# The last of 32 sequences through dense expert pairs instead of routed blocks, in a mixture-of-experts layer

## The chip, the core and the metric

The kernel runs on one core of a Trainium2 chip. The metric is the device time of one execution in microseconds (us). Five engines of the core work on it, each with its own program: TensorE (PE in the profile), VectorE (DVE), ScalarE (ACT), GpSimd (POOL) and SyncE (SP), which issues most of the DMA transfers. The engines wait for one another through semaphores.

## The reference

Input are 32 sequences of 512 byte tokens. In four steps each gets its output `h` of 512x128 (all in float32):

```
h = concat(emb_2[id2], emb_3[id3], emb_4[id4]) @ proj_w.T + proj_b     # hashed n-grams of the tokens
h = h + linear_attention_with_decay(layernorm(h))
x = layernorm(h)
scores = x @ w_gate.T                                # 64 experts
top_vals, top_idx = top_k(scores, 6)
comb[t, top_idx] = softmax(top_vals)                 # 0 for the other 58 experts
routed = sum over e: comb[:, e] * ((silu(x @ w1[e].T) * (x @ w3[e].T)) @ w2[e])     # inner size 64
shared = (silu(x @ w_sg.T) * (x @ w_su.T)) @ w_sd.T                                 # inner size 256
h = h + routed + shared
```

## The kernel before, in words

A sequence of 512 tokens is handled as four chunks of 128. The work is laid out in rounds `t`, each cut into 8 slots; every engine's program is the same list of rounds and slots, written out at build time. In round `t`, `first_half(t)` computes the embedding and attention of sequence `t`, and `second_half(t - 1)` the second layer norm, the shared expert, the top six of the scores and the mixing weights `comb` of sequence `t - 1`.

The routed experts are not computed on whole sequences. Each token is copied six times, once for each of its experts, into rows of a DRAM buffer `x_dram` that are grouped by expert in blocks of 128. POOL does that in `send(s)` (line 488): 24 indirect scatters for a sequence, 4 chunks x 6 experts (line 497), after DVE has worked out the row numbers `idx` (`lay_out`, `find_places`, `find_weights`). The sequences are gathered in groups (`GROUPS`, 4, 8, 8, 8 and 4 of them), each with its own rows; a group of n sequences has room for the blocks that it can need at most, in quads of 4 blocks: 40, 64, 64, 64, 40 quads, 272 in all.

A quad is loaded by SP (`load_quad`, line 390: its 512 rows and the weights of its four blocks' experts, each fetched by an owner number read from a register), turned by PE (line 910), copied by ACT (544), raised by PE to gate and linear part (1045), multiplied by ACT and DVE (548, 879), lowered by PE (1055), copied by ACT (558) and stored by SP to `y_dram` (416). Then POOL gathers a sequence's results back in `fetch(s, c)` (line 500): 24 indirect gathers (line 508) into a ring of 8 chunks, `y_got`. Each chunk waits until the sums of the chunk 8 before it are done (`s_sum_chunk`, line 506). DVE adds the six rows with their weights (`add_up`, line 862), and SP stores the sum. POOL also gathers the embeddings, 12 transfers a sequence (`embed`, line 476, transfer at 484).

The order is set by the planner `rounds()` (line 62). It gives each round the sequence to send (`dispatch`, two rounds behind its first half), the quads, and the sequence to fetch (`combine`, once all quads of its group are done in earlier rounds). A round has up to 6 quads, or 11 when there is a fetch, and 5 from round 34 on (`quads_in`, line 55). In round `t` POOL embeds, then sends, then fetches; DVE adds up in round `t + 1` what was fetched in round `t`, one chunk in each odd slot, before that slot's quads. Before the change there are 52 rounds with work: quads in rounds 7 to 45, except 14; the last send in round 33; fetches in rounds 14 to 17 and 24 to 51, so that rounds 46 to 51 have only a fetch each.

The functions and places that the change touches: the constants and `rounds()`; in SP's program the loop over slots; in ACT's, DVE's and PE's programs `second_half` and the loop over slots.

## Time and profile before

| | us |
|---|---|
| median of 3 runs | 2481.24 |
| lowest and highest of them | 2478.87, 2483.46 |
| the profiled execution | 2483.45 |
| its span, first to last instruction | 2481.7 |

The profile is of one execution. Its time is 1.75 us longer than its span. Engine names in it are those above; PEld is TensorE's loading of weights, which runs beside its matmuls, and SPq is SyncE issuing DMA transfers. A matmul in float32 of PE has two records. "PEclk" is the granted TensorE clock as a share of 2.4 GHz; it is at one of two levels at a time, 1.2 or 2.4 GHz, so that 0.50 in a stretch means the lower level throughout. "DMA" is the mean busy share of the core's 16 DMA engines. "x" is a count. "issue", where a wait is named, is time in which the engine waited for nothing that the profile shows. The mean granted clock of the span is 0.768.

### The profile page before, as it was taken

How to read it: one execution, taken by the hardware profiler on the slowest of the kernel's cores; microseconds unless marked ns; L12 is line 12 of the kernel's file. 1: busy time of each engine (PE TensorE's matmuls, PEld its weight loads, DVE VectorE, ACT ScalarE, POOL GpSimd, SP SyncE). 2: the span in 40 equal slices, each digit the busy share in tenths (PEclk: the TensorE clock that was granted, in tenths of full speed). 3: DMA queues.
4: the chain of work that ended last, by engine and by line, in shares of the span. 5: the costliest groups of instructions: out<-in, count | busy, mean ns of one | idle time of the engine just before them, and what ended most of it. 6: DMA issues, size and time to landing. Idle time of an engine off the chain costs nothing.

```text
span 2481.7 us, 42864 instructions
## 1 busy us (share of the span) xinstructions
PE 1469.6 (59%) x11377; PEld 1165.6 (47%) x11377; DVE 1372.1 (55%) x6253; ACT 704.3 (28%) x1474; POOL 1854.9 (75%) x1940
## 2 busy tenths in 40 slices
PE   4555566777667766677777776556665555554000
PEld 3444455555545555555566565445544444443000
DVE  5567666666666556666656666566653333333222
ACT  1111233343223333333333333223332222222000
POOL 6777777767677777777777777777777777777776
PEclk8777788888778777788888887778887766776555
DMA  6974336656537776666678887747888888887222
GB/s 234 395 262 146 98 113 184 193 171 177 166 96 224 223 215 172 188 181 180 181 222 244 235 229 227 211 122 233 235 250 255 252 244 242 245 248 211 70 73 61
DMA packets 570883, 490.53 MB, mean 198 GB/s; under 512 B 59793, under 2 KB 527506, under 8 KB 570642
## 3 DMA queue, kind: packets, MB, share of 16 engines
q1 hardware_dynamic: 509202, 361.85, 48.1%
q0 software_dynamic: 61440, 125.95, 18.3%
q8 instruction: 92, 1.51, 0.3%
q14 instruction: 149, 1.22, 0.2%
HBM read 298.81 MB, written 188.74 MB: 196 GB/s over the span
## 4 chain that ended last, share of the span: by engine, by line
POOL 35%; PE 20%; DVE 16%; issue 15%; DMA 5%; SPq 5%; DVEq 3%; ACT 1%; POOLq 0%
POOL y_got L508 18%; POOL x_dram L497 11%; POOL gath L484 5%; DMA x_rows<-x_dram 4%; PE ps_u L1045 4%; PE ps_b L948 3%; SPq L406 2%; PE ps_y L1055 2%; PE ps_x L910 2%; PE ps_e L1011 2%; DVE xn L704 2%; SPq L402 1%; PE ps_a L973 1%; DVE spent L858 1%; DVE stats L682 1%
## 5 line engine op out<-in xcount | busy, mean ns | idle before, releaser
L497 POOL DMA_INDIRECT x_dram<-xn,idx x768 | 752.3, 980 | 259.6 <-issue 232.0
L508 POOL DMA_INDIRECT y_got<-y_dram,idx x768 | 728.8, 949 | 234.1 <-issue 232.9
L1045 PE MATMUL ps_u<-x_cols,w_exp 128*64 128x128 f32 x4352 | 393.8, 338 | 146.2 <-DVE hid L879 144.3
L484 POOL DMA_INDIRECT gath<-emb,ids x384 | 367.6, 957 | 118.2 <-issue 115.7
L1045 PEld LDWEIGHTS ps_u<-x_cols,w_exp 128*64 128x64 f32 x4352 | 312.6, 172 | 207.5 <-issue 203.5
L870 DVE SCALAR_TENSOR_TENSOR acc<-y_got,weight,acc 128x128 f32<-128x128 f32 x768 | 270.9, 353 | 227.9 <-DMA y_got<-y_dram,idx 168.4
L910 PE MATMUL ps_x<-ident,x_rows 128*128 128x128 f32 x1088 | 210.5, 326 | 271.0 <-DMA x_rows<-x_dram 270.5
L879 DVE TENSOR_TENSOR hid<-gated,ps_u 128x256 f32<-128x256 f32 x272 | 113.4, 417 | 394.2 <-ACT gated L548 393.8
L910 PEld LDWEIGHTS ps_x<-ident,x_rows 128*128 128x128 f32 x1088 | 151.6, 167 | 339.5 <-DMA x_rows<-x_dram 297.2
L544 ACT ACTIVATE x_cols<-ps_x 128x512 f32<-128x512 f32 x272 | 162.1, 596 | 406.2 <-PE ps_x L910 404.2
L1055 PE MATMUL ps_y<-w_exp,hid 64*128 64x128 f32 x2176 | 242.2, 352 | 0.8 <-ACT y_rows L558 0.8
L558 ACT ACTIVATE y_rows<-ps_y 128x256 f32<-128x256 f32 x544 | 179.0, 381 | 114.2 <-PE ps_y L1055 110.2
L1055 PEld LDWEIGHTS ps_y<-w_exp,hid 64*128 64x128 f32 x2176 | 181.3, 233 | 64.2 <-issue 63.0
L548 ACT ACTIVATE gated<-ps_u 128x256 f32<-128x256 f32 x272 | 104.3, 384 | 347.9 <-PE ps_u L1045 344.3
L858 DVE SCALAR_TENSOR_TENSOR spent<-place,comb 128x64 f16<-128x64 f32 x768 | 168.7, 280 | 0.0
L910 PE MATMUL ps_d<-ident,xn 128*128 128x128 f32 x128 | 31.9, 397 | 164.7 <-DVE xn L704 164.7
L948 PE MATMUL ps_b<-proj,emb_t 128*128 128x128 f32 x768 | 115.9, 319 | 0.9 <-DVE emb_t L712 0.9
L751 DVE TENSOR_TENSOR s_hid_t<-s_gate_t,ps_e 128x512 f32<-128x512 f32 x64 | 43.9, 686 | 127.4 <-PE ps_e L1011 127.4
L948 PEld LDWEIGHTS ps_b<-proj,emb_t 128*128 128x128 f32 x768 | 111.5, 233 | 5.5 <-issue 3.0
L973 PE MATMUL ps_a<-scores,xn 128*128 128x128 f32 x256 | 67.3, 354 | 73.2 <-DVE scores L732 73.2
L910 PEld LDWEIGHTS ps_d<-ident,xn 128*128 128x128 f32 x128 | 22.0, 205 | 170.6 <-DVE xn L704 170.4
L910 PE MATMUL ps_a<-ident,xn 128*128 128x128 f32 x128 | 32.8, 405 | 116.6 <-DVE xn L704 116.6
(165 smaller groups left out, 2179.3 us busy)
## 6 DMA issues: line engine op xcount, KB each, us to landing
w_exp<-experts SPq DMA_DIRECT2D x1088, 128.0 KB
x_rows<-x_dram SPq DMA_DIRECT2D x272, 256.0 KB
y_dram<-y_rows SPq DMA_DIRECT2D x272, 256.0 KB
x_dram<-y_rows SPq DMA_DIRECT2D x12, 4096.0 KB, 27.9
x_dram<-xn,idx POOLq DMA_INDIRECT x768
y_got<-y_dram,idx POOLq DMA_INDIRECT x768
out<-res SPq DMA_DIRECT2D x32, 256.0 KB
acc<-out SPq DMA_DIRECT2D x32, 256.0 KB, 4.4
```

Of the source, the lines that this page charges most:

```text
L484: pool.indirect_dma_start(gath[:, s % GATH_RING, n, c, :], None, emb[n], bass.IndirectOffsetOnAxis(ap=ids[:, n, at:at + 1], axis=0)).then_ ...
L497: pool.indirect_dma_start(x_dram[g % BUFS], bass.IndirectOffsetOnAxis(ap=idx[:, s, c, k:k + 1], axis=0), xn2[:, s % XN_RING, c, :], None). ...
L508: pool.indirect_dma_start(y_got[:, r % YG_RING, k, :], None, y_dram[g % BUFS][0:QUADS[g] * QUAD * P, :], bass.IndirectOffsetOnAxis(ap=idx[ ...
L544: act.activation(x_cols[:, q % 2, :], ps_x[:, :], ACT.Copy).then_inc(s_xc, 1)
L558: act.activation(y_rows[:, q % Y_RING, h::2, :], ps_y[h][:, 0:PAIRS * P].rearrange("p (a d) -> p a d", a=PAIRS), ACT.Copy).then_inc(s_y, 1)
L858: dve.scalar_tensor_tensor(out=spent[:, c, k, :], in0=place[:, c, :], scalar=place8[:, c, k:k + 1], in1=comb[:, s % RANK_RING, c, :], op0= ...
L870: last = dve.scalar_tensor_tensor(out=part, in0=y_got[:, r % YG_RING, k, :], scalar=weight[:, s, c, k:k + 1], in1=part, op0=ALU.mult, op1= ...
L879: dve.tensor_tensor(hid[:, q % 2, :], gated[:, :], ps_u[:, PAIRS * P:2 * PAIRS * P], ALU.mult).then_inc(s_hid, 1)
L910: last = pe.transpose(chunk(dst, c), part, ident[:, :])
L948: last = pe.matmul(chunk(ps_b, c), emb_t[:, n, c * P:(c + 1) * P], proj[:, n, :], start=(n == 0), stop=(n == NGRAMS - 1))
L1045: last = pe.matmul(ps_u[above, at], w_exp[:, q % W_RING, j, half * INTER:(half + 1) * INTER], chunk(x_cols[:, q % 2, :], j), start=True, s ...
L1055: last = pe.matmul(chunk(ps_y[j % 2], j // 2), chunk(hid[above, q % 2, :], j // 2), w_exp[above, q % W_RING, j, P:2 * P], start=True, stop ...
```

## The change

The first 31 sequences (`ROUTED`) go on as before. The last one is no longer sent, laid out in blocks or fetched, and the last group has 3 sequences: 34 quads in place of 40, 266 in all. The planner's limit of 5 quads begins a round earlier, at round 33.

For the last sequence all 64 experts are computed on all 512 tokens, in 32 units; a unit is a pair of experts, whose two inner sizes of 64 fill the 128 rows of PE. For each unit PE multiplies the turned sequence `dense_x` by the pair's gate weights (into `ps_a`), ACT applies Silu, PE multiplies by the linear weights (into `ps_b`), DVE multiplies the two and then by `spread`, in which the mixing weights of the two experts stand for all 512 tokens, repeated over 64 partitions each; PE multiplies by the down weights and accumulates all 32 units in one PSUM bank (`ps_d`). The down matmul is issued two positions behind its unit. At the end ACT copies the sum, PE turns it, DVE adds what the shared expert left, and SP stores the result.

The mixing weights are 0 for experts that a token has not chosen. In round 32 PE turns `comb`, ACT copies it to `comb_t` (64 experts x 512), SP stores it to DRAM in round 33 and loads two rows of it for each unit into `spread`, which uses the memory of the embedding gathers, a ring of 12. Pair weights come from a new DRAM tensor, a ring of 8. Six units are loaded in round 33, slot 7; from then on each unit loads the one six ahead. Units may only be placed from round 34 on, none in a round with quads and up to 9 in one without.

In DVE's `second_half`, the running count `seen16` is left out for the last sequence, and a drain is added before the mixing weights are computed, for all sequences. For the last sequence PE's counting matmuls in slot 6 and DVE's `rank` are left out too. The rest of the second half is unchanged. The core of the diff:

```diff
-GROUPS = (4, 8, 8, 8, 4)
+DENSE = 1
+ROUTED = SEQS - DENSE
+EXPERT_PAIRS = EXPERTS // 2
+BATCH = 2
+GROUPS = (4, 8, 8, 8, 3)
...
+PAIR_RING, SPREAD_RING, UNIT_LEAD = 8, 12, 6
+UNITS_BESIDE, UNITS_ALONE = 0, 9
...
-    if t >= SEQS + 2:
+    if t >= ROUTED + 2:
...
+def unit_stream():
+    stream, ends = [], []
+    for first in range(0, DENSE, BATCH):
+        batch = range(first, min(first + BATCH, DENSE))
+        units = [("unit", d, p) for p in range(EXPERT_PAIRS) for d in batch]
+        stream += units[:2] + ends + units[2:]
+        ends = [("end", d, 0) for d in batch]
+    return stream + [("none", 0, 0)] * 2 + ends
...
+        u = []
+        if t >= SEQS + 2:
+            u = stream[next_u:next_u + (UNITS_BESIDE if q else UNITS_ALONE)]
...
+        dense_x = sb("dense_x", [P, DENSE, SEQ_LEN])
+        comb_t = sb("comb_t", [EXPERTS, SEQ_LEN])
+        w_pair = sb("w_pair", [P, PAIR_RING, 3 * P])
...
+        spread = gath[:, :, :, :, :].rearrange("p a n c d -> p (a n) (c d)")
+        silu, weighed, dense_t, dense_acc = s_gate_t, s_hid_t, emb_t, h2
...
+        def slot_units(t, slot):
+            n = len(units[t])
+            at = range(position0[t] + n * slot // SLOTS, position0[t] + n * (slot + 1) // SLOTS)
+            return [(i, stream[i], stream[i - 2] if i >= 2 else ("none", 0, 0)) for i in at]
...
+            def load_unit(n):
+                e = unit_of[n]
+                _, d, p = e
+                pair = pair_of(e)
+                if n == 0:
+                    sp.wait_ge(s_emb_ps, NGRAMS * SEQS)
+                if n == 0 or pair_of(unit_of[n - 1]) != pair:
+                    if pair >= PAIR_RING:
+                        sp.wait_ge(s_low_ps, units_through(pair - PAIR_RING))
+                    sp.dma_start(w_pair[:, pair % PAIR_RING, :], expert_pairs[p, :, :]).then_inc(s_w_pair[pair % PAIR_RING], 16)
+                if p == 0:
+                    sp.wait_ge(s_comb_store, 16 * (d + 1))
+                if n >= SPREAD_RING:
+                    sp.wait_ge(s_weighed, n - SPREAD_RING + 1)
+                sp.dma_start(spread[:, n % SPREAD_RING, :],
+                             comb_dram[d, 2 * p:2 * p + 2, :][:, None, :].to_broadcast([2, INTER, SEQ_LEN])
+                             ).then_inc(s_spread[n % SPREAD_RING], 16)
+            def dense_back(d):
+                s = ROUTED + d
+                sp.wait_ge(s_spill[s % RES_RING], 16 * (s // RES_RING + 1))
+                if d >= BATCH:
+                    sp.wait_ge(s_dense_out[d % BATCH], 16 * (d // BATCH))
+                sp.dma_start(dense_acc[:, d % BATCH, :, :], out[s, :, :, :]).then_inc(s_dense_back[d % BATCH], 16)
+            def dense_store(d):
+                sp.wait_ge(s_dense_sum, d + 1)
+                sp.dma_start(out[ROUTED + d, :, :, :], dense_acc[:, d % BATCH, :, :]).then_inc(s_dense_out[d % BATCH], 16)
...
+                    if t == SEQS + 1 and slot == SLOTS - 1:
+                        for n in range(UNIT_LEAD):
+                            load_unit(n)
+                    for i, e, _ in slot_units(t, slot):
+                        if e[0] == "unit" and unit_no[e] + UNIT_LEAD < len(unit_of):
+                            load_unit(unit_no[e] + UNIT_LEAD)
+                        if e[0] == "unit" and e[2] == EXPERT_PAIRS - PAIR_RING:
+                            dense_back(e[1])
+                        if e[0] == "end":
+                            dense_store(e[1])
...
+                    if slot == 0 and ROUTED <= t - 2 < SEQS:
+                        d = t - 2 - ROUTED
+                        sp.wait_ge(s_combt, d + 1)
+                        sp.dma_start(comb_dram[d, :, :], comb_t[:, :]).then_inc(s_comb_store, 16)
...
+            def unit_gate(e):
+                n = unit_no[e]
+                act.wait_ge(s_gate_ps, n + 1)
+                if n == 0:
+                    act.wait_ge(s_shid, SHARED * SEQS)
+                if n >= 2:
+                    act.wait_ge(s_weighed, n - 1)
+                act.activation(silu[:, n % 2, :], ps_a[:, :], ACT.Silu).then_inc(s_silu, 1)
+            def dense_out(e):
+                d = e[1]
+                act.wait_ge(s_low_ps, unit_no[e] + 1)
+                if d >= BATCH:
+                    act.wait_ge(s_end_ps, d - BATCH + 1)
+                act.activation(dense_t[:, d % BATCH, :], (ps_d, ps_e)[d % BATCH][:, :], ACT.Copy).then_inc(s_dense_t, 1)
...
+                        if slot == 6 and b >= ROUTED:
+                            d = b - ROUTED
+                            act.wait_ge(s_combt_ps, d + 1)
+                            if d:
+                                act.wait_ge(s_comb_store, 16 * d)
+                            act.activation(comb_t[:, :], ps_e[0:EXPERTS, :], ACT.Copy).then_inc(s_combt, 1)
...
+                    if s < ROUTED:
+                        dve.memset(seen16[:, 0, :], 0.0)
+                        for c in range(CHUNKS):
+                            dve.drain()
+                            last = dve.tensor_tensor(seen16[:, c + 1, :], seen16[:, c, :], mask16[:, c, :], ALU.add)
+                        last.then_inc(s_mask, 1)
                     dve.wait_ge(s_exp, s + 1)
+                    dve.drain()
...
+            def unit_hidden(e):
+                n = unit_no[e]
+                dve.wait_ge(s_silu, n + 1)
+                dve.wait_ge(s_lin_ps, n + 1)
+                dve.tensor_tensor(silu[:, n % 2, :], silu[:, n % 2, :], ps_b[:, :], ALU.mult).then_inc(s_product, 1)
+                dve.wait_ge(s_spread[n % SPREAD_RING], 16 * (n // SPREAD_RING + 1))
+                dve.drain()
+                dve.tensor_tensor(weighed[:, n % 2, :], silu[:, n % 2, :], spread[:, n % SPREAD_RING, :],
+                                  ALU.mult).then_inc(s_weighed, 1)
+            def dense_sum(d):
+                part = dense_acc[:, d % BATCH, :, :]
+                dve.wait_ge(s_dense_back[d % BATCH], 16 * (d // BATCH + 1))
+                dve.wait_ge(s_end_ps, d + 1)
+                dve.tensor_tensor(part, chunked(ps_a), part, ALU.add).then_inc(s_dense_sum, 1)
...
-                    if slot == SLOTS - 1 and 0 <= b < SEQS:
+                    if slot == SLOTS - 1 and 0 <= b < ROUTED:
                         lay_out(b)
+                    for _, e, low in slot_units(t, slot):
+                        if e[0] == "unit":
+                            unit_hidden(e)
+                        if e[0] == "end":
+                            dense_sum(e[1])
...
+                if slot == 6 and s >= ROUTED:
+                    pe.wait_ge(s_shid, SHARED * (s + 1))
+                    pe.wait_ge(s_comb, s - ROUTED + 1)
+                    for c in range(CHUNKS):
+                        last = pe.transpose(chunk(ps_e, c)[0:EXPERTS, :], comb[:, s % RANK_RING, c, :], ident[:, :])
+                    last.then_inc(s_combt_ps, 1)
...
+            def unit_raise(i, e, low):
+                if e[0] == "unit":
+                    n = unit_no[e]
+                    pair = pair_of(e)
+                    if n == 0:
+                        pe.wait_ge(s_h2, SEQS)
+                        pe.wait_ge(s_res, SEQS)
+                        pe.wait_ge(s_combt, DENSE)
+                    else:
+                        pe.wait_ge(s_silu, n)
+                    if ends_to(i):
+                        pe.wait_ge(s_dense_sum, ends_to(i))
+                    pe.wait_ge(s_w_pair[pair % PAIR_RING], 16 * (pair // PAIR_RING + 1))
+                    pe.matmul(ps_a[:, :], w_pair[:, pair % PAIR_RING, 0:P], dense_x[:, e[1], :],
+                              start=True, stop=True).then_inc(s_gate_ps, 1)
+                if low[0] == "unit":
+                    _, d, p = low
+                    m = unit_no[low]
+                    pe.wait_ge(s_weighed, m + 1)
+                    if p == 0 and d >= BATCH:
+                        pe.wait_ge(s_dense_t, d - BATCH + 1)
+                    pe.matmul((ps_d, ps_e)[d % BATCH][:, :], w_pair[:, pair_of(low) % PAIR_RING, 2 * P:3 * P], weighed[:, m % 2, :],
+                              start=(p == 0), stop=(p == EXPERT_PAIRS - 1)).then_inc(s_low_ps, 1)
+                if e[0] == "unit":
+                    if n:
+                        pe.wait_ge(s_product, n)
+                    pe.matmul(ps_b[:, :], w_pair[:, pair % PAIR_RING, P:2 * P], dense_x[:, e[1], :],
+                              start=True, stop=True).then_inc(s_lin_ps, 1)
+                if e[0] == "end":
+                    pe.wait_ge(s_dense_t, e[1] + 1)
+                    pe.wait_ge(s_silu, units_to(i))
+                    if ends_to(i):
+                        pe.wait_ge(s_dense_sum, ends_to(i))
+                    transposes(ps_a, [chunk(dense_t[:, e[1] % BATCH, :], c) for c in range(CHUNKS)], s_end_ps)
...
+        "expert_pairs": np.concatenate([
+            a["L0_ffn_w1"].reshape(EXPERT_PAIRS, 2 * INTER, P).transpose(0, 2, 1),
+            a["L0_ffn_w3"].reshape(EXPERT_PAIRS, 2 * INTER, P).transpose(0, 2, 1),
+            a["L0_ffn_w2"].reshape(EXPERT_PAIRS, 2 * INTER, P)], axis=2),
```

## Rows read from the trace of the kernel before

**Rows 1.** The page, busy time of each engine, share of the span, instructions.
```profile
PE 1469.6 (59%) x11377; PEld 1165.6 (47%) x11377; DVE 1372.1 (55%) x6253; ACT 704.3 (28%) x1474; POOL 1854.9 (75%) x1940
```

**Rows 2.** Waits of POOL: whom for, us in total, times, longest.
```profile
POOL y_got L508 <- issue: 232.9, 764, 0.3
POOL x_dram L497 <- issue: 232.0, 761, 0.3
POOL gath L484 <- issue: 115.7, 380, 0.3
POOL x_dram L497 <- DVE idx L854: 27.3, 6, 5.8
...
POOL y_got L508 <- DMA y_dram<-y_rows: 0.6, 2, 0.3
```

**Rows 3.** Timeline of all engines, the end.
```profile
2472.64 0.94 POOL L508 DMA_INDIRECT y_got<-y_dram,idx  x1 [0.31 <-issue]
2475.28 2.48 DVE L870 SCALAR_TENSOR_TENSOR acc<-y_got,weight,acc 128x128 f32<-128x128 f32 x6 [5.01 <-DMA y_got<-y_dram,idx]
2477.83 0.38 SPq L455 DMA_DIRECT2D out<-acc  x1
```

**Rows 4.** Timeline of POOL, round 33: start, duration; the last send's first scatter, next gather.
```profile
1871.69 1.00 POOL L497 DMA_INDIRECT x_dram<-xn,idx  x1 [0.30 <-issue]
...
1902.46 0.98 POOL L508 DMA_INDIRECT y_got<-y_dram,idx  x1 [0.30 <-issue]
```

**Rows 5.** The page, groups by line: busy us, mean ns, idle before.
```profile
L508 POOL DMA_INDIRECT y_got<-y_dram,idx x768 | 728.8, 949 | 234.1 <-issue 232.9
```

**Rows 6.** Table by stage: PE, PEld, DVE, ACT, POOL busy; PEclk, DMA share, GB/s.
```profile
1200.00:1400.00 200.00, 150.68 (x1257) 121.54 (x1257) 122.96 (x588) 74.44 (x160) 152.12 (x158) 0.82 0.76 220
...
1900.00:2280.00 380.00, 216.54 (x1820) 167.48 (x1816) 131.70 (x370) 106.12 (x261) 287.69 (x303) 0.72 0.87 246
...
2000.00:2100.00 100.00, 58.60 (x448) 45.35 (x448) 34.19 (x94) 26.14 (x64) 75.60 (x81) 0.64 0.85 240
2100.00:2200.00 100.00, 57.74 (x479) 44.71 (x480) 34.59 (x95) 27.52 (x68) 75.62 (x81) 0.74 0.86 244
...
2250.00:2300.00 50.00, 18.89 (x172) 14.68 (x172) 17.31 (x48) 9.89 (x25) 37.87 (x40) 0.67 0.68 190
2300.00:2350.00 50.00, 0.00 (x0) 0.00 (x0) 14.62 (x42) 0.00 (x0) 37.79 (x40) 0.50 0.28 69
```

**Rows 7.** Timeline of all engines in the last round with quads, round 45.
```profile
2266.75 0.65 SPq L397 DMA_DIRECT2D x_rows<-x_dram  x1
...
2269.28 2.48 DVE L870 SCALAR_TENSOR_TENSOR acc<-y_got,weight,acc 128x128 f32<-128x128 f32 x6
...
2270.07 0.94 POOL L508 DMA_INDIRECT y_got<-y_dram,idx  x1 [0.30 <-issue]
...
2279.18 0.66 ACT L558 ACTIVATE y_rows<-ps_y 128x256 f32<-128x256 f32 x2 [0.90 <-PE ps_y L1055]
```

**Rows 8.** Timelines: 128x512 matmuls at the full and the low clock, a Silu of 128x512.
```profile
1016.49 1.92 PE L1011 MATMUL ps_e<-xn_t,su 128*128 128x512 f32 x2
1018.20 0.85 PE L910 MATMUL ps_x<-ident,x_rows 128*128 128x128 f32 x4
...
1124.26 1.02 PE L1004 MATMUL ps_d<-xn_t,sg 128*128 128x512 f32 x2
1125.12 1.02 PE L1011 MATMUL ps_e<-xn_t,su 128*128 128x512 f32 x2
...
1345.72 0.60 ACT L590 ACTIVATE s_gate_t<-ps_d 128x512 f32<-128x512 f32 x1 [0.93 <-PE ps_d L1004]
```

**Rows 9.** Groups of DVE by line and shape: busy us, mean ns, idle before.
```profile
L751 DVE TENSOR_TENSOR s_hid_t<-s_gate_t,ps_e 128x512 f32<-128x512 f32 x64 | 43.9, 686 | 127.4 <-PE ps_e L1011 127.4
...
L697 DVE SCALAR_TENSOR_TENSOR root<-root,var_eps 128x4 f32<-128x4 f32 x192 | 32.4, 169 | 15.2 <-issue 0.8
...
L727 DVE TENSOR_TENSOR keyed_out<-keyed_t,powers 128x384 f32<-128x384 f32 x32 | 17.6, 550 | 0.0
```

More of the change, by code:

```diff
@@ L85, in rounds, with build @@
         combine.append(c)
+        units.append(u)
         t += 1
-    return dispatch, quads, combine
-def build(nc, x, emb, proj_t, rows, basis_t, coeff_t, wg_t, sg_t, su_t, sd_t, experts, x_dram, y_dram, out):
+    return dispatch, quads, combine, units
+def build(nc, x, emb, proj_t, rows, basis_t, coeff_t, wg_t, sg_t, su_t, sd_t, experts, expert_pairs, x_dram, y_dram, comb_dram, out):
     ctx = ExitStack()
@@ L307, in build @@
         s_out = [sem(f"s_out{b}") for b in range(ACC_RING)]
+        s_comb = sem("s_comb")
+        s_combt_ps = sem("s_combt_ps")
+        s_combt = sem("s_combt")
+        s_comb_store = sem("s_comb_store")
+        s_w_pair = [sem(f"s_w_pair{b}") for b in range(PAIR_RING)]
+        s_spread = [sem(f"s_spread{b}") for b in range(SPREAD_RING)]
+        s_gate_ps = sem("s_gate_ps")
+        s_silu = sem("s_silu")
+        s_lin_ps = sem("s_lin_ps")
+        s_product = sem("s_product")
+        s_weighed = sem("s_weighed")
+        s_low_ps = sem("s_low_ps")
+        s_dense_t = sem("s_dense_t")
+        s_end_ps = sem("s_end_ps")
+        s_dense_back = [sem(f"s_dense_back{b}") for b in range(BATCH)]
+        s_dense_sum = sem("s_dense_sum")
+        s_dense_out = [sem(f"s_dense_out{b}") for b in range(BATCH)]
         block = ctx.enter_context(nc.Block())
-        dispatch, quads, combine = rounds()
+        dispatch, quads, combine, units = rounds()
         ROUNDS = len(quads) + 3
@@ L315, in build @@
         combine += [[]] * 3
+        units += [[]] * 3
         last_quad = QUAD0[-1] - 1
@@ L347, in slot_ticks, with units_to, ends_to, pair_of @@
             return tick_plan[t][n * slot // SLOTS:n * (slot + 1) // SLOTS]
+        stream = unit_stream()
+        unit_no = {}
+        for e in stream:
+            if e[0] == "unit":
+                unit_no[e] = len(unit_no)
+        unit_of = list(unit_no)
+        position0 = [sum(len(units[k]) for k in range(t)) for t in range(ROUNDS)]
+        def slot_units(t, slot):
+            n = len(units[t])
+            at = range(position0[t] + n * slot // SLOTS, position0[t] + n * (slot + 1) // SLOTS)
+            return [(i, stream[i], stream[i - 2] if i >= 2 else ("none", 0, 0)) for i in at]
+        def units_to(i):
+            return sum(1 for e in stream[:i] if e[0] == "unit")
+        def ends_to(i):
+            return sum(1 for e in stream[:i] if e[0] == "end")
+        def pair_of(e):
+            return e[1] // BATCH * EXPERT_PAIRS + e[2]
+        def units_through(pair):
+            return sum(1 for e in unit_of if pair_of(e) <= pair)
+        def xt_of(s):
+            return xn2_t[:, :] if s < ROUTED else dense_x[:, s - ROUTED, :]
         def sent_all(engine, g):
@@ L996, in second_half @@
                     for c in range(CHUNKS):
-                        last = pe.matmul(ps_e[:, c * EXPERTS:(c + 1) * EXPERTS], chunk(xn2_t, c), wg[:, :],
+                        last = pe.matmul(ps_e[:, c * EXPERTS:(c + 1) * EXPERTS], chunk(xt_of(s), c), wg[:, :],
                                          start=True, stop=True)
@@ L1003, in second_half @@
                         pe.wait_ge(s_sgate, SHARED * s + m)
-                    pe.matmul(ps_d[:, :], chunk(sg, m), xn2_t[:, :], start=True, stop=True).then_inc(s_sgate_ps, 1)
+                    pe.matmul(ps_d[:, :], chunk(sg, m), xt_of(s), start=True, stop=True).then_inc(s_sgate_ps, 1)
                 if slot in (3, 4):
@@ L1010, in second_half @@
                         pe.wait_ge(s_logits, s + 1)
-                    pe.matmul(ps_e[:, :], chunk(su, m), xn2_t[:, :], start=True, stop=True).then_inc(s_slin_ps, 1)
+                    pe.matmul(ps_e[:, :], chunk(su, m), xt_of(s), start=True, stop=True).then_inc(s_slin_ps, 1)
                 if slot == 5:
@@ L1018, in second_half @@
                     last.then_inc(s_sdown_ps, 1)
-                if slot == 6:
+                if slot == 6 and s >= ROUTED:
[4 more added lines that the diff above has]
+                    last.then_inc(s_combt_ps, 1)
+                if slot == 6 and s < ROUTED:
                     if s == 0:
@@ L1065, in _ @@
                         second_half(b, slot)
+                    for i, e, low in slot_units(t, slot):
+                        unit_raise(i, e, low)
                     for q, u, y in slot_ticks(t, slot):
```

52 lines of the change are left out of this document (31 added, 21 removed).

## The prediction, made before the changed kernel was run

> **What bounds the kernel now.** I began with the page's busy shares [rows 1]: POOL leads with 1854.9 us of a span of 2481.7, and no other engine passes 60%. 75% doesn't look like a bound until one asks what the other 25% is, so the second view is POOL's own waits [rows 2]. There the reader is to see that nearly all idle time is "issue": 232.9 + 232.0 + 115.7 = 580.6 us, in 1905 pieces of 0.3 us, one in front of each indirect transfer. POOL's last transfer starts at 2472.64 [rows 3], so real waits come to 2472.64 - 1854.9 - 580.6 = 37 us in the whole execution, 27.3 of them for indices of DVE. POOL issues its 1920 indirect transfers (32 sequences x 60) practically end to end. The kernel's time is the number of indirect transfers times their pitch, and a piece behind the last.
>
> The pitch stands in POOL's timeline and in the groups by line. A send of one sequence is 24 scatters from 1871.69 to the first gather at 1902.46, so 30.8 us [rows 4]. The fetches take (728.8 + 234.1) / 768 = 1.254 us each, 30.1 us for a sequence [rows 5]. The third view, a table by stage, shows the end [rows 6]: from 2300 on PE and ACT do nothing, DVE only the sums, and POOL goes on at its pitch (40 gathers in 50 us). Those are the last fetches; the last round of quads ends at about 2279.8, when PE's last down-projection and its evacuation have passed [rows 7]. What follows the last gather is its landing, six sums of DVE, a store: 2472.64 to 2481.7 = 9.1 us [rows 3].
>
> Before 2280 DMA is the second limit (0.85 to 0.87 busy, 240 to 246 GB/s [rows 6]), though POOL never waits for it there: its waits on stores of y are 0.6 us in all [rows 2].
>
> **What the change removes.** One sequence is no longer sent or fetched. (1) 24 scatters, in a round in which POOL had both a send and a fetch: 30.8 us. (2) 24 gathers, and with them a whole round at the end: 30.1 us. Both lie on POOL, which has no gaps to put them into, so together **60.9 us**. (3) Six quads (272 to 266): by POOL's bound worth nothing; on PE and DMA they make room. I worked the planner's loop through: until round 32 nothing differs; rounds 33 to 45 have 5 quads and one fetch each (round 33 had 11 quads, a send and a fetch), and rounds 46 to 50 have one fetch each, where there were six such rounds. The 35 positions of the unit stream fall in rounds 46 to 49, as 9, 9, 9 and 8. Fewer DVE instructions (the places and weights of one sequence, 24 sums, one layout) are worth nothing, since they are hidden behind POOL.
>
> **What it adds.**
> - On POOL: nothing. No new instruction stands in its program.
> - On PE: 96 matmuls of 128x512 f32. Two such matmuls in a row at the full 2.4 GHz start 0.86 us apart (1124.26, 1125.12), and at 1.2 GHz the next instruction starts 1.71 us behind (1016.49 to 1018.20) [rows 8]. A unit is 3 x 0.86 = 2.6 us of PE, or 5.1.
> - On ACT: one Silu of 128x512 a unit, 0.60 us [rows 8], beside PE.
> - On DVE: two products of 128x512, the first out of PSUM 0.69 us, the second with both inputs in SBUF. That one isn't in the trace; between 0.55 (128x384, SBUF) and 0.69 (128x512, PSUM) I take 0.69 [rows 9]. So 1.4 us a unit. Queued among them are the sums that remain, 2.48 us for a chunk [rows 3], 4 a round: a round of DVE is 9 x 1.4 + 4 x 2.5 = 22.6 us, less than POOL's 30.1.
> - The order of waits is a pipeline: the gate matmul of a unit waits only for the previous Silu, the linear one for the previous product, the down matmul for the product of two units earlier. So at the full clock a unit costs PE's 2.6 us, and up to 1.1 more (2.48 x 4 / 9) if each chunk of sums blocks PE in full: **2.6 to 3.7 us**.
> - On SP and DMA: 64 loads, 192 + 256 KB a unit. Six units are loaded ahead, in round 33: 2.7 MB, at 246 GB/s 11 us of a stage that is near DMA's limit, in which 6 quads of 1 MB less are moved. 12 issues of at most 0.65 us [rows 7] lie behind two quads already asked for. Cost 0, with 11 us as the bound on when the quads end.
> - One drain of DVE in each sequence's slot 5. It can reach the time only where POOL waits for indices, 6 times; the drains between small DVE operations cost under 0.1 us (15.2 us idle before 192) [rows 9]: 0, at most 0.6. Transposing and storing the weights is one PE, one ACT and one DMA step in a round where POOL has a fetch to do: 0.
>
> **Does the cover hold?** The dense work must be done before POOL needs DVE again. A gather waits until the sums two sequences back have freed its buffer. POOL's last six gathers would start at 2472.64 - 60.9 - 5 x 1.25 = 2405.5. They need the last sums of the sequence three from the end, which stand on DVE behind 32 units (positions 0 to 31 of the stream). Units start when the quads end: 2279.8 - 30.8 = 2249. That leaves 156 us for 32 units, **4.9 us a unit**, or 4.5 with the 11 us of prefetch. At the full clock 2.6 to 3.7 fits with a quarter to spare. At the clock granted in the last stretches with quads (0.64 to 0.74, PE at 38 to 59% busy [rows 6]) it is 3.5 to 4.0, and 4.6 to 5.1 if the sums block PE in full: at the edge. A stretch mostly at 1.2 GHz doesn't fit.
> One wait of POOL comes nearer: fetch of sequence 20 needs quads up to 231, which were done in round 37 and now are in round 39, just before it. It is lowered in the third of that round's five steps, 12 us ahead at POOL's pace, 8 with a store's landing (2477.83 to 2481.7 [rows 3]), 3 us late with the prefetch's 11: cost 0, at most 3.
>
> **The sum.** The profiled execution took 2483.45 for a span of 2481.7. 2483.45 - 60.9 = 2422.6. That execution lies 2.2 us above the median of 2481.24, so I expect the median at 2420.4, and say **2421**.
>
> **The rivals.**
> 1. *The dense stretch at 1.2 GHz.* For: each quad stretch has whole groups at 1.2 GHz, and where PE was idle 0.50 stands [rows 6]. Against: PE has hardly a gap in this stretch, and in the busiest 200 us stretch (PE 150.68) the grant is 0.82. Price: 32 units x 5.1 to 6.2 = 163 to 198, so the sums are freed at 2412 to 2447 instead of 2405: 7 to 42 us later, 2428 to 2463, the lower end being the likelier since DVE's work then fits behind PE's.
> 2. *DVE holds POOL up.* If POOL can't work while DVE runs a product with both inputs in SBUF, 32 x 0.69 = 22 us come back: 2443. Against it in this trace: the sums also read both inputs from SBUF, and a gather that runs under them takes 0.94 us like any other (2270.07, under the sums of 2269.28 to 2271.76 [rows 7]). The Trainium skill ("SBUF — State Buffer", section "SBUF: two separate sides") speaks of this danger: it has DVE and GpSimd share a port pair under an exclusive lock, taken among others by a DVE op with two SBUF inputs against a GpSimd op that reads SBUF. By that rule the time is this rival's; the gathers under the sums don't show it.
> 3. *Slower: feeding the units.* Each weight load reads two DRAM rows of 2 KB, each 64 times. No row of the trace does that. If the reads spread like others, 256 KB take 1.0 us at 246 GB/s; if one row is served as by one of 16 engines, 17 us. It decides from the point where a unit takes over (2405.5 + 60.9 - 2249) / 32 = 6.8 us: above it the kernel is slower than before. At 17 us a unit it would end near 2249 + 544 + 18 = 2810. For: the many reads of one place. Against: 448 KB a unit at 3.7 us is 121 GB/s, beside 69 of the last stage [rows 6], while the stage before moves 246; and loads run six units ahead.
> 4. *It doesn't save what it says.* Only if some other engine set the time in rounds 33 to 45 would the send's 30.8 us stay (2451), and only if the end's round were hidden as well, all of it (2481). The waits of POOL speak against both [rows 2].
>
> The Trainium skill ("TensorE: Matmul & The Clock Gate", section "HAM oscillation — how this bites in real kernels") warns that PE gaps while loads are awaited throw the clock back to the low level, and so speaks for rival 1 if the units wait for sums or loads. By that rule the time would be 2428 and more.
>
> **How the numbers follow.** Forecast (POOL's pitch, cover holds) 0.76; rival 1 0.14; rival 2 0.03; rival 3 0.04; rival 4 0.03 (0.02 of it partial). A change under 0.2% (5 us) can't be told from none here. Faster: 0.76 + 0.14 + 0.03 + 0.02 = 0.95. Same 0.01 (rival 4 in full), slower 0.04 (rival 3). The low end is the forecast less the spread of the runs (2.4) and 2 us for a shorter tail: 2416. The high end takes in a few us at sequence 20, rival 2, and the likelier half of rival 1: 2446.
>
> **What the profile would show.** POOL: 1872 indirect transfers at 1.25 to 1.28 us, waits still about 37 us. PE busy in the last 150 us, with 192 records of 128x512 (two a matmul) at 592 ns. From the last quad to the last gather some 163 us; 9 us behind the last gather. Wrong would be: POOL waiting for DVE's sums in the last two fetches (rival 1 or 3; the units' pitch and clock tell which), gathers longer than 0.95 us there (rival 2), POOL waiting for y's stores at sequence 20, or DVE waiting for the weight loads.

## The result: slower, where faster was forecast

The changed kernel takes 2504.41 us (median of 4 runs, 2503.65 to 2511.33) against 2480.27 before (4 runs, 2478.87 to 2483.46). The ratio is 1.0102, with a 95% interval of 1.0081 to 1.0122: slower by 1%, where 2421 was forecast. The profiled execution has a span of 2502.1 us. Line numbers of the changed kernel differ from those of before: POOL's scatters are L625, its result gathers L636, its embedding gathers L612, DVE's sums L1029. SP loads a unit's expert weights at L510 (called pair loads below) and its mixing weights at L515; these stand in the memory of `gath`, so the profile calls them gath<-comb_dram.

The page, busy time by engine, and three of its rows of 40 slices (62.6 us each), as [rows 1] of before:

```profile
PE 1563.1 (62%) x11406; PEld 1188.5 (48%) x11406; DVE 1400.0 (56%) x6207; ACT 714.7 (29%) x1484; POOL 1811.2 (72%) x1892
...
PE   4554567777666765777777767557761555557553
...
POOL 6777777777677777777777777777777775777733
PEclk8777788888888877888888888678785777668776
```

POOL's busy time fell by 43.7 us, near the 46.3 that 48 transfers make (24 scatters of 0.980 us and 24 gathers of 0.949 on the mean). The saving was made, and then given back in waits. POOL's waits, as [rows 2]:

```profile
POOL y_got L636 <- issue: 224.3, 736, 0.3
POOL y_got L636 <- DVE acc L1029: 52.6, 7, 12.1
POOL x_dram L625 <- DVE idx L1013: 30.8, 7, 6.2
POOL y_got L636 <- DMA y_dram<-y_rows: 20.8, 1, 20.8
```

Two rows are new in size: 52.6 us for DVE's sums, where 0.6 stood, and one wait of 20.8 for a store of y, where all such waits were 0.6. They explain the miss nearly alone. The forecast has the last gather start at 2472.64 - 60.9 = 2411.7. It starts at 2489.0, 77.3 later. The growth of the waits for sums (52.0), for the store (20.2) and for indices (3.5), with 2.6 of POOL's own busy time, makes 78.3. The last piece, from the last gather to the end, grew from 9.1 to 13.1 us.

**The first hole, in round 33.** SP's timeline there (start, duration of the issue): six units are loaded ahead.

```profile
1886.76 0.63 SPq L510 DMA_DIRECT2D w_pair<-expert_pairs  x1
1887.43 0.71 SPq L515 DMA_DIRECT2D gath<-comb_dram  x1
...
1895.33 6.92 SPq L510 DMA_DIRECT2D w_pair<-expert_pairs  x1
...
1909.76 6.12 SPq L510 DMA_DIRECT2D w_pair<-expert_pairs  x1
...
1916.47 6.08 SPq L499 DMA_DIRECT2D y_dram<-y_rows  x1
```

The first four issues take 0.5 to 0.7 us. From the third unit on the issue of a pair load takes 5 to 7, and so does the store of y behind the last unit; the load of mixing weights right behind each pair load still takes 0.5 to 0.8. SP is held from 1886.8 to 1922.6, and it also issues the quads' loads. Table by stage (columns as in [rows 6]):

```profile
1900.00:1930.00 30.00, 0.00 (x0) 0.00 (x0) 0.00 (x0) 0.00 (x0) 22.69 (x24) 0.50 0.44 126
1930.00:1960.00 30.00, 17.11 (x140) 13.27 (x140) 10.28 (x29) 8.12 (x20) 22.71 (x24) 0.66 0.82 238
```

PE does nothing for 30 us while DMA is only 44% busy: it isn't bytes that are short. The quads are late by it when POOL comes to the fetch of sequence 20, and there it waits the 20.8 us.

**The second, in the dense stretch.** Timeline of two of its units:

```profile
2326.89 5.96 SPq L510 DMA_DIRECT2D w_pair<-expert_pairs  x1
...
2329.52 2.05 PE L1262 MATMUL ps_a<-dense_x,w_pair 128*128 128x512 f32 x2 [2.52 <-DMA w_pair<-expert_pairs]
...
2333.52 6.11 SPq L510 DMA_DIRECT2D w_pair<-expert_pairs  x1
...
2336.57 2.05 PE L1262 MATMUL ps_a<-dense_x,w_pair 128*128 128x512 f32 x2 [2.77 <-DMA w_pair<-expert_pairs]
```

Units come every 6.8 to 7 us, and what PE waits for is the pair load (62.9 us in 23 waits; DVE waits 29.1 us more for mixing weights). The line of the pair load (ns of an issue, min/median/max, and its time to landing) shows it slow in both:

```profile
L510 SPq DMA_DIRECT2D w_pair<-expert_pairs x32: 429/4359/6916, 1886.8 to 2454.1; - x32
...
DMA to landing us min/median/max: 3.2/14.7/17.6
```

A plain 192 KB, 128 partitions of 1.5 KB, needs 14.7 us to land. Meanwhile DMA is far from full:

```profile
2300.00:2350.00 50.00, 31.59 (x56) 12.02 (x56) 22.44 (x46) 5.38 (x9) 38.11 (x40) 0.86 0.43 125
2350.00:2400.00 50.00, 29.82 (x43) 10.71 (x44) 17.26 (x36) 4.18 (x7) 27.53 (x29) 0.74 0.38 116
```

From 2350 on POOL's ring of 8 chunks is full, and it advances only as DVE gets to its sums between late units (27.53 us busy of 50 instead of 38). The last dense unit passes DVE at 2471.3. That it ends so late shows in the last two of POOL's gathers that wait; behind the second of them twelve gathers remain, itself included:

```profile
2460.87 0.95 POOL L636 DMA_INDIRECT y_got<-y_dram,idx  x1 [5.94 <-DVE acc L1029]
...
2474.87 0.99 POOL L636 DMA_INDIRECT y_got<-y_dram,idx  x1 [6.80 <-DVE acc L1029]
```

### The profile page after: what moved, and what is told of

Same layout as the page of the kernel before. It is cut to its first block, busy times and chain, and to the rows that moved or that the text cites. A ratio compares the mean times of both kernels' runs of the same rounds, so it can differ in the third digit from the quotient of the medians.

```text
span 2502.1 us, 42863 instructions
## 1 busy us (share of the span) xinstructions
PE 1563.1 (62%) x11406; PEld 1188.5 (48%) x11406; DVE 1400.0 (56%) x6207; ACT 714.7 (29%) x1484; POOL 1811.2 (72%) x1892
## 4 chain that ended last, share of the span: by engine, by line
POOL 30%; PE 19%; DVE 14%; issue 13%; DMA 12%; SPq 9%; DVEq 3%; ACT 1%; POOLq 0%
POOL x_dram L625 15%; POOL y_got L636 8%; DMA x_rows<-x_dram 6%; POOL gath L612 6%; DMA w_pair<-expert_pairs 4%; PE ps_u L1234 4%; SPq L489 3%; PE ps_b L1128 2%; PE ps_y L1244 2%; PE ps_x L1090 2%; SPq L485 2%; SPq L510 2%; PE ps_e L1193 1%; DVE acc L1029 1%; DVE xn L859 1%
## 5 line engine op out<-in xcount | busy, mean ns | idle before, releaser
L636 POOL DMA_INDIRECT y_got<-y_dram,idx x744 | 710.2, 955 | 297.7 <-issue 224.3
L625 POOL DMA_INDIRECT x_dram<-xn,idx x744 | 727.9, 978 | 255.5 <-issue 224.7
L1234 PE MATMUL ps_u<-x_cols,w_exp 128*64 128x128 f32 x4256 | 381.8, 336 | 156.7 <-DVE hid L1054 156.4
L612 POOL DMA_INDIRECT gath<-emb,ids x384 | 366.9, 955 | 118.2 <-issue 116.3
L1234 PEld LDWEIGHTS ps_u<-x_cols,w_exp 128*64 128x64 f32 x4256 | 303.1, 170 | 216.4 <-issue 215.2
L1029 DVE SCALAR_TENSOR_TENSOR acc<-y_got,weight,acc 128x128 f32<-128x128 f32 x744 | 262.1, 352 | 102.5 <-DMA y_got<-y_dram,idx 42.5
L1244 PE MATMUL ps_y<-w_exp,hid 64*128 64x128 f32 x2128 | 233.8, 349 | 0.8 <-ACT y_rows L686 0.8
L1244 PEld LDWEIGHTS ps_y<-w_exp,hid 64*128 64x128 f32 x2128 | 174.6, 230 | 62.0 <-issue 60.9
L1017 DVE SCALAR_TENSOR_TENSOR spent<-place,comb 128x64 f16<-128x64 f32 x744 | 163.3, 280 | 0.0
L1128 PE MATMUL ps_b<-proj,emb_t 128*128 128x128 f32 x768 | 110.1, 308 | 1.8 <-DVE emb_t L867 1.8
L1128 PEld LDWEIGHTS ps_b<-proj,emb_t 128*128 128x128 f32 x768 | 105.7, 223 | 6.1 <-issue 4.6
```

What stands on the lines that cost most here:

```text
L612: pool.indirect_dma_start(gath[:, s % GATH_RING, n, c, :], None, emb[n], bass.IndirectOffsetOnAxis(ap=ids[:, n, at:at + 1], axis=0)).then_ ...
L625: pool.indirect_dma_start(x_dram[g % BUFS], bass.IndirectOffsetOnAxis(ap=idx[:, s, c, k:k + 1], axis=0), xn2[:, s % XN_RING, c, :], None). ...
L636: pool.indirect_dma_start(y_got[:, r % YG_RING, k, :], None, y_dram[g % BUFS][0:QUADS[g] * QUAD * P, :], bass.IndirectOffsetOnAxis(ap=idx[ ...
L1017: dve.scalar_tensor_tensor(out=spent[:, c, k, :], in0=place[:, c, :], scalar=place8[:, c, k:k + 1], in1=comb[:, s % RANK_RING, c, :], op0= ...
L1029: last = dve.scalar_tensor_tensor(out=part, in0=y_got[:, r % YG_RING, k, :], scalar=weight[:, s, c, k:k + 1], in1=part, op0=ALU.mult, op1= ...
L1128: last = pe.matmul(chunk(ps_b, c), emb_t[:, n, c * P:(c + 1) * P], proj[:, n, :], start=(n == 0), stop=(n == NGRAMS - 1))
```

## The experiments

The theories at this point. A: the mixing weights' load, of shape 2 x 64 x 512 on the DRAM side (two rows, each repeated for 64 partitions), is carried by two of the 16 DMA engines only, because its outermost size is 2. What SP issues behind it then queues on those two engines, and SP itself stands when their queues are full. B, the mechanism of the prediction's rival 3: many reads of one DRAM row are slow. C: the bytes of a unit are too many beside the gathers.

**e1: two loads, one for each expert.** The same rows are read as often, but the outermost size is 64.

```diff
-                sp.dma_start(spread[:, n % SPREAD_RING, :],
-                             comb_dram[d, 2 * p:2 * p + 2, :][:, None, :].to_broadcast([2, INTER, SEQ_LEN])
-                             ).then_inc(s_spread[n % SPREAD_RING], 16)
+                for half in range(2):
+                    sp.dma_start(spread[half * INTER:(half + 1) * INTER, n % SPREAD_RING, :],
+                                 comb_dram[d, 2 * p + half:2 * p + half + 1, :].to_broadcast([INTER, SEQ_LEN])
+                                 ).then_inc(s_spread[n % SPREAD_RING], 16)
```

(DVE's wait counts 32 for a unit instead of 16.)

> Each unit's 256 KB of mixing weights are loaded by two transfers, one for each expert (64 partitions, outer size 64), in place of one whose outer size is 2. Theory A (the single load runs on two of the 16 DMA engines, 128 KB on each, and what SP issues behind it queues on those two): weight loads land in about 5 us instead of 15, SP's issue of a pair load takes 0.4 to 0.7 us instead of 4.4, units take 2.6 to 3.7 us instead of 6.8, POOL waits under 40 us in all, and the time is 2421 (2416 to 2428). Theory B (64 reads of one DRAM row are slow on however many engines): nothing changes, 2504. Theory C (the sheer bytes, 448 KB a unit beside the gathers): nothing changes either.

Measured: 2428.53 us (2427.26 to 2429.76), ratio to before 0.978 (0.9764 to 0.9796). The line of the pair load, and a stage of the dense stretch:

```profile
L510 SPq DMA_DIRECT2D w_pair<-expert_pairs x32: 333/334/705, 1890.1 to 2343.0; - x32
...
DMA to landing us min/median/max: 2.4/3.8/7.2
```

```profile
2300.00:2350.00 50.00, 44.63 (x100) 18.15 (x100) 38.31 (x78) 10.15 (x17) 38.41 (x39) 1.00 0.86 232
```

B and C fall: the same reads and the same bytes now pass in a stage that moves 232 GB/s, with an issue of 0.33 us and a landing of 3.8. Units are (2363.2 - 2270.9) / 31 = 3.0 us apart, and POOL's waits are back:

```profile
POOL x_dram L626 <- DVE idx L1014: 32.7, 7, 6.5
...
POOL y_got L637 <- DVE acc L1030: 0.9, 3, 0.3
```

The single edit is worth 76 us. The time is 0.5 us above the range expected of it (2416 to 2428), which e7 takes up.

**e2: the same nominal shape from different rows.** The last sequence gets weights that aren't its own, so its output is not the layer's; the same holds for e5.

```diff
-                             comb_dram[d, 2 * p:2 * p + 2, :][:, None, :].to_broadcast([2, INTER, SEQ_LEN])
+                             experts[2 * p:2 * p + 2, :, :].rearrange("e (r a) n -> e r (a n)", a=2)
```

> The single transfer keeps its shape of 2 x 64 x 512, but reads 128 different rows of the experts' tensor instead of two rows 64 times each. The mixing weights of the last sequence are therefore replaced by other numbers. Theory A (two DMA engines): as the changed kernel, 2504 (2498 to 2512), pair loads landing in 15 us. Theory B (one DRAM row read many times): about 2421.

Measured: 2429.79 us (one run), pair loads landing in 2.6 us (median). Taken as planned, this speaks for B and against A. But e1 had just shown the repeated rows to be fast. The flaw was in the test: the two experts are neighbours, so the source is one contiguous run, and nothing forces an outermost size of 2 on it. It needed e5.

**e5: different rows that can't be merged.**

```diff
-                             comb_dram[d, 2 * p:2 * p + 2, :][:, None, :].to_broadcast([2, INTER, SEQ_LEN])
+                             experts[p:p + 33:32, :, :].rearrange("e (r a) n -> e r (a n)", a=2)
```

> e2 settled less than it was meant to: its source, two neighbouring experts, is one contiguous stretch of DRAM, so its two outer pieces can be merged into one run of 128 rows. Here the same transfer reads expert p and expert p + 32, 128 different rows that can't be merged, so that an outer size of 2 must stay. The mixing weights of the last sequence are again replaced by other numbers. Theory A (an outer size of 2 gives two DMA engines): as the changed kernel, about 2504 (2495 to 2512), pair loads landing in about 15 us, units 6.7 to 6.8 us apart. Theory B (it was the repeated reading of a row, in a transfer of this shape): about 2429, pair loads landing in 3 to 4 us.

Measured: 2510.49 us (one run); units (2478.0 - 2296.5) / 31 = 5.85 us apart on the mean, where 6.7 to 6.8 was expected. The first units, which were loaded ahead, pull the mean down, and in the changed kernel it is (2471.3 - 2290.3) / 31 = 5.84. From the ninth unit on it is 6.8 in both. The pair loads' line:

```profile
L510 SPq DMA_DIRECT2D w_pair<-expert_pairs x32: 466/4345/6430, 1892.2 to 2459.2; - x32
...
DMA to landing us min/median/max: 4.4/14.8/17.3
```

No row is read twice, and it is as slow as the changed kernel. Between e2 and e5 only the distance of the two pieces differs, and between them lie 81 us. The reading is that it is the outermost size as the transfer carries it. The distance itself, 4 MB in e5, is a rival that no run isolates; against it stands the changed kernel, as slow with rows 2 KB apart.

The profile's DMA packets, each with start, duration and size, show the two engines more directly. A row of the mixing weights is a packet of 2 KB, a size that doesn't occur between 2300 and 2350 before the change. In the changed kernel, in that stretch, two such packets are in flight for 29.5 of the 50 us, one for 12.6, more than two for 2.5, and never more than 4. In e5 it is the same (two for 28.5 us, never more than 4). In e1 there are up to 18 at a time, in e2 up to 20; a number above 16 says that the packets of one engine can overlap in time.

**e6: half the columns in the same shape.**

```diff
-                sp.dma_start(spread[:, n % SPREAD_RING, :],
-                             comb_dram[d, 2 * p:2 * p + 2, :][:, None, :].to_broadcast([2, INTER, SEQ_LEN])
+                sp.dma_start(spread[:, n % SPREAD_RING, 0:SEQ_LEN // 2],
+                             comb_dram[d, 2 * p:2 * p + 2, 0:SEQ_LEN // 2][:, None, :].to_broadcast([2, INTER, SEQ_LEN // 2])
```

> The single transfer of outer size 2 loads only the first 256 of the 512 columns, so 128 KB instead of 256; the other half of the mixing weights is whatever stood there, which changes the last sequence's output. Theory A in the form that the bytes on two engines set the pace (128 KB at some 19 GB/s an engine in 6.7 us): half of it, 3.3 to 3.6 us a unit, near the 3.0 of PE, so the time comes near e1: 2428 to 2440. If the cost is one for each row piece (64 on each engine, whatever their length): pace still 6.7 us, 2504. If it is a fixed cost of such a transfer: likewise 2504.

Measured: 2435.58 us (one run), units (2389.5 - 2276.5) / 31 = 3.65 us apart.

```profile
L510 SPq DMA_DIRECT2D w_pair<-expert_pairs x32: 332/2690/3852, 1890.2 to 2376.8; - x32
...
DMA to landing us min/median/max: 3.6/9.9/11.0
```

The mean of 3.65 isn't yet the pace of the loads. Up to the 17th, units pass at the times between them that e1 has, and only then do the loads set it. SP's timeline shows that pace, here and (last two rows) in the changed kernel:

```profile
2306.20 3.32 SPq L510 DMA_DIRECT2D w_pair<-expert_pairs  x1
...
2310.12 3.30 SPq L510 DMA_DIRECT2D w_pair<-expert_pairs  x1
...
2314.03 3.21 SPq L510 DMA_DIRECT2D w_pair<-expert_pairs  x1
```

```profile
2333.52 6.11 SPq L510 DMA_DIRECT2D w_pair<-expert_pairs  x1
...
2340.39 6.12 SPq L510 DMA_DIRECT2D w_pair<-expert_pairs  x1
```

That is 3.9 us a unit against 6.8 to 6.9, and the packets go the same way: 49 ns for a packet of 1 KB, 86 for one of 2 KB (medians from 2300 to 2350). Each unit puts on each of the two engines 64 of these packets (128 KB in the changed kernel, 64 KB here) and a sixteenth of the pair load, 12 KB. So 140 KB take 6.8 us and 76 KB take 3.9, which is 21.1 and 20.0 GB/s for one engine, the gathers and sums that share it not counted. The pace follows the bytes of the most loaded engine; a cost of the row pieces alone (64 in both) or a fixed cost of the transfer would have left it at 6.8.

**e3: the units loaded ahead are loaded late.**

```diff
-                    if t == SEQS + 1 and slot == SLOTS - 1:
+                    if t == SEQS + 13 and slot == SLOTS - 1:
```

> The six units loaded ahead are issued in round 45 instead of round 33; the loads keep their shape. Theory A: the hole in the quads after round 33 and POOL's wait of 20.8 us at sequence 20 are gone (DMA busy above 0.8 from 1900 to 2000 instead of 0.71), the quads end near 2250; but all 32 units are then fed at 6.7 us each, from about 2250: the last is fed near 2465, and the time is 2485 to 2505. Were the prefetch the only cost, it would be 2421 to 2430.

Measured: 2502.48 us (2500.29 to 2503.29), ratio 1.0077 (1.006 to 1.0093). The hole is gone, and so is the wait on y's stores; the same stretch as above, and POOL's longest kind of wait:

```profile
1900.00:1930.00 30.00, 16.64 (x146) 12.81 (x148) 11.25 (x32) 8.86 (x22) 22.68 (x25) 0.71 0.87 247
```

```profile
POOL y_got L636 <- DVE acc L1029: 76.8, 12, 12.6
```

Yet the time is the same within 2 us. The quads end earlier and the first unit passes DVE at 2260.5 instead of 2290.3, but all 32 units are now fed at (2470.8 - 2260.5) / 31 = 6.78 us, and the last passes DVE at 2470.8, where it was 2471.3. What the six units cost early they cost late: what POOL no longer waited for at sequence 20 it waited for at the end (76.8 instead of 52.6).

**e4: only the units loaded ahead keep the old shape.** The 26 later units are loaded as in e1:

```diff
+                if n < UNIT_LEAD:
+                    sp.dma_start(spread[:, n % SPREAD_RING, :],
+                                 comb_dram[d, 2 * p:2 * p + 2, :][:, None, :].to_broadcast([2, INTER, SEQ_LEN])
+                                 ).then_inc(s_spread[n % SPREAD_RING], 16)
+                    return
```

> The 26 later units are loaded by two transfers each, the six ahead keep the single one in round 33. Theory A: the dense stretch keeps up with POOL (units 2.6 to 3.7 us), and what stays is POOL's wait of about 20 us at sequence 20, which nothing hides: 2436 to 2446. If the hole in round 33 costs more than that wait, above 2446; if it is caught up, 2421.

Measured: 2450.68 us (2448.12 to 2457.84), ratio 0.9879 (0.9859 to 0.9899): 22 us above e1, mainly for this wait of POOL, which nothing hides:

```profile
POOL y_got L642 <- DMA y_dram<-y_rows: 21.3, 2, 21.0
```

The time lies above the range expected (2436 to 2446), which was counted from the forecast's 2421; counted from e1 it would be inside. Six transfers of a bad shape cost 22 us, in a stretch where the forecast had put them down at nothing. So either part alone costs something (22 us with only the prefetch in the bad shape, e4 over e1; 74 with all units loaded late in it, e3 over e1), and both together cost 76: they are not a sum.

**e7: the added drain only where it is needed.** On e1:

```diff
                     dve.wait_ge(s_exp, s + 1)
-                    dve.drain()
+                    if s >= ROUTED:
+                        dve.drain()
```

> e1 with the added drain of VectorE only for the last sequence. In e1 POOL's waits for indices are 32.7 us against 27.3 before, and its last embedding gather starts 3.6 us later than before (1568.8 to 1565.2). If the drain does that, the waits go back to 27 to 28 us, the last embedding gather to about 1565.5, and the time to 2425.5. If it doesn't (the code's layout, or other noise of the early rounds), 2428.5 stays.

Measured: 2423.95 us (5 runs, 2423.1 to 2429.93), ratio 0.9771 (0.9757 to 0.9784). The waits went as expected:

```profile
POOL x_dram L626 <- DVE idx L1015: 26.6, 6, 5.8
```

6.1 us less than in e1, and the other profiles bear it out: with the drain in all sequences these waits are 29.5 to 32.7 us (seven kernels: the changed one and e1 to e6), without it 27.3 (before) and 26.6. The median time is 4.6 lower than e1's, but the intervals of the two ratios overlap, the profiled execution was the slowest of the five (2429.93), and the last embedding gather starts at 1567.1, between 1565.2 before and 1568.8 in e1. That the drain costs POOL some 2 to 6 us of waiting is shown; that the whole of it reaches the time is likely and not settled.

**e8 and e9: two dense sequences.** With well-shaped loads the exchange is good, so e8 makes it twice, on e7:

```diff
-DENSE = 1
+DENSE = 2
-GROUPS = (4, 8, 8, 8, 3)
+GROUPS = (4, 8, 8, 8, 2)
-UNITS_BESIDE, UNITS_ALONE = 0, 9
+UNITS_BESIDE, UNITS_ALONE = 2, 10
```

> e7 with the last two sequences dense, groups of 4, 8, 8, 8, 2, two units beside the quads in each round from 34 on and up to 10 in a round without. POOL has another 48 transfers less, 60.9 us: its bound is 2365. But 64 units of 3.0 us stand on TensorE and DMA: 24 beside the quads, the other 40 behind them. The quads ended at 2268 in e1, with 6 quads less at about 2235, and 24 units of 0.35 MB at 240 GB/s put back 35 us: 2270 + 40 x 3.0 + 20 = 2410. So 2400 to 2420, bound by DMA and TensorE and no more by POOL. If the dense work fits beside POOL after all, 2370.

Measured: 2394.03 us (2392.39 to 2398.88), ratio 0.9656 (0.9641 to 0.9671), better than both kernels and than my estimate, whose low end was 2400. The last unit passes DVE at 2358.4; POOL's last gather starts at 2382.2, so POOL is still the bound, after a wait for quads:

```profile
POOL y_got L637 <- DMA y_dram<-y_rows: 27.5, 1, 27.5
```

e9 moves the units behind the quads that this fetch needs:

```diff
-        if t >= SEQS + 2:
+        if t >= SEQS + 8:
...
-                    if t == SEQS + 1 and slot == SLOTS - 1:
+                    if t == SEQS + 7 and slot == SLOTS - 1:
...
-UNITS_BESIDE, UNITS_ALONE = 2, 10
+UNITS_BESIDE, UNITS_ALONE = 4, 10
```

> In e8 POOL waits 27.5 us for the stores of y before it fetches sequence 20, and its last gather (2382.2) starts 23 us after the last dense unit (2358.4). Here units stand beside the quads only from round 40 on, behind the quads that this fetch needs, 4 a round instead of 2, and their first six are loaded in round 39. If the 12 units that stood beside the quads until round 39 delayed them (12 x 0.35 MB at 250 GB/s = 17 us), the wait falls to about 10 us, the dense work still ends near 2358, and the time falls by 17 us to 2377 (2372 to 2384). If the wait comes from 5 quads a round being DMA's own pace, it stays, and so does 2394.

Measured: 2387.37 us (2386.89 to 2391.65), ratio 0.9627 (0.9611 to 0.9643), the fastest of all. But only a third of what was expected came: the wait is 22.3 us instead of 27.5, not 10. Taking the units away left the quads' pace from 1900 to 2050 as it was, 24 quads in both (counted by ACT's copies of `x_cols`). DMA moves 254 GB/s there, and PE waits 62.0 of the 150 us for quads to land. That points to DMA as the limit, but no run isolates it: in e8 the same stretch moved 262 GB/s, at a DMA share of 0.92.

```profile
1900.00:2050.00 150.00, 88.13 (x680) 66.10 (x680) 53.20 (x143) 39.86 (x96) 111.89 (x118) 0.68 0.89 254
```

## Why the prediction was wrong

**What bounds the kernel** was right: POOL's pitch. **What the change removes** was right in size. In e1, where only one load's shape differs from the change, the last gather starts at 2418.9 instead of 2472.64: 53.7 us earlier of the 60.9 forecast. 5.4 us of the missing 7.2 are the longer waits for indices, and most of the rest is POOL's busy time (1810.7 us, where 1854.9 - 46.3 = 1808.6 was to be expected).

**The step that failed** is "On SP and DMA: 64 loads, 192 + 256 KB a unit", with the sentence it rests on in rival 3, "if the reads spread like others, 256 KB take 1.0 us at 246 GB/s". I counted a transfer's bytes and divided them by the rate of the whole DMA system, and asked only whether many reads of one row would be slow. The shape was in the diff: `to_broadcast([2, INTER, SEQ_LEN])` has an outermost size of 2. It takes 6.8 us a unit on two engines, and not 1.0; it also holds the pair load of 192 KB behind it, and SP. The ends that I gave, 1.0 and 17 us, held the measured value, but the mechanism in between was missing, and rival 3 with its chance of 0.04 had another one. That its point of decision, 6.8 us a unit, is the measured pace is chance: it assumed units from 2249 on and only six gathers behind the last of them, where the first dense matmul starts at 2287.4 and twelve gathers wait (from 2474.87 on). The Trainium skill has the rule ("DMA: Bandwidth & Descriptors", section "Why a DMA increments its semaphore by 16 and not by 1"): the microcode that generates a transfer's descriptors looks at the slowest dimension of each side that isn't of size 1, and takes the largest number of engines, up to 16, that divides both. For 2 and 128 that gives 2. The times of e1, e5 and e6 and the packets in flight agree with it; e2 (2429.79 us, up to 20 packets at a time) suggests that a 2 that can be merged doesn't count as one. It was the rule to look for, since it speaks against the change, and I read two others.

**"Cost 0, with 11 us as the bound"** for the six units loaded ahead failed for the same reason: 22 us in e4. It also took for granted that "12 issues of at most 0.65 us" stay so short, though the longest issue of a quad's load before the change was 2.1 us (line 397). That a long issue is one that waits for room in the queues of the two engines is the likely reason, and inferred: the profile shows the issue, not the queue.

**"Does the cover hold?"** The 2249 at which units were to start was too early. It took the whole 30.8 us that POOL saves in round 33 off the quads' end as well, and in e1 the first dense matmul starts at 2268.0, 12 us before the 2279.8 at which the quads ended. In the changed kernel the last twelve gathers, and not six, stand behind the last unit. The 2.6 to 3.7 us a unit held in e1 (3.0), so the slack was there anyway. The **wait at sequence 20**, "0, at most 3", was 20.8 in the changed kernel and 0.3 in e1; the place was rightly named, the delay ahead of it wrong.

**The drain**, "0, at most 0.6", was a term too small: the waits for indices differ by 6.1 us between e1 and e7. Its own price was right ("under 0.1 us"): VectorE is idle 2.9 us in 32 times before the operation behind the drain in e1, and 0.2 before the change. But single waits of POOL grow by more than that, from 3.33 to 5.05 us at 580, and one of 1.30 near 430 is new, in the changed kernel and in e1 alike. How 0.08 us of VectorE become this stays open.

**Rival 1** (low clock) fell: the granted clock of e1's dense stretch is 1.00 (2300 to 2350), and in the changed kernel, with PE waiting for loads, 0.74 to 0.86. **Rival 2** (DVE holds POOL up) is small if anything: from 2300 to 2350 in e1, with DVE 77% busy, a gather takes 38.41 / 39 = 0.985 us instead of 0.945 [rows 6]. That is 2 us in 50 gathers, where the rival had 22; what causes it wasn't tried. **Rival 4** fell with e1.

## What to carry to other kernels

Read a transfer's outermost size on both sides before dividing its bytes by the full rate: here an outermost 2 that can't be merged put everything on two DMA engines, at some 21 GB/s each, and what shared those engines waited too. The signs in a profile are an issue of several us, a plain load of 192 KB that lands in 15 us instead of 4, and a DMA share of 0.4 while an engine waits for loads. And where work is moved off the bounding engine, price the wait at its next dependence as well: a buffer ring or a store can give the whole saving back.

## What the runs showed of the hardware that I had not expected

- Two DMA engines carry a load of 2 x 64 x 512 (e5: 81 us slower than the mergeable source of e2; mostly two of its packets in flight, never more than 4), at 20 to 21 GB/s each beside the other traffic (140 KB in 6.8 us, 76 KB in 3.9). The two-engine reading rests on these figures; the profile doesn't number the engines.
- While such loads are outstanding, SP's issues of pair loads, of stores of y and of stores of sums take up to 6.9 us (6.08 for a store of 256 KB at 1916.47, 6.09 for a store of sums at 2361.42), where the median of a pair load's issue in e1 is 0.33. The load of mixing weights right behind a pair load stays at 0.65 (median; longest 2.1).
- 64 reads of the same 2 KB of DRAM pass about as well as reads of different rows, when spread: e1's halves (128 KB each) land in 4.0 us, e2's 256 KB from other rows in 3.2, a packet takes 84 ns at the median in both, and neither is waited for.
